# Context in six pieces a batch, the last group's sums kept on chip, one share of the down weights turned ahead

**Profiler page.** The page is one execution under the profiler, slowest core; times in us unless marked ns, Lnnn a source line. Parts: engine busy times, 40 slices in busy tenths (PEclk is TensorE's granted clock), DMA queues, the critical chain, the costliest instruction groups (busy, mean ns, idle before and its releaser), DMA issues. The chain is left out here.

```text
span 1597.0 us, 25675 instructions
## 1 busy us (share of the span) xinstructions
PE 1518.2 (95%) x10712; PEld 1027.0 (64%) x10712; DVE 984.1 (62%) x1548; ACT 746.0 (47%) x923; POOL 51.1 (3%) x71
## 2 busy tenths in 40 slices
PE   5999999898899989899989999899999999999998
PEld 5887333685433578433568433376888888888886
DVE  5553999585699595699685599655434333243333
ACT  4334899233699533699633699523212212112111
POOL 1000000100000100000100000000000000000000
PEclk9998999899799999799999899999999999999999
DMA  8342000643200443100442500270201001010002
GB/s 241 138 143 119 8 9 9 178 142 104 89 9 16 134 139 110 53 9 15 126 147 84 237 9 16 54 270 11 69 0 54 27 27 53 0 53 27 0 27 79
DMA packets 56252, 121.18 MB, mean 76 GB/s; under 512 B 15680, under 2 KB 35408, under 8 KB 51536
## 3 DMA queue, kind: packets, MB, share of 16 engines
q1 hardware_dynamic: 43440, 70.04, 12.9%
q0 software_dynamic: 12704, 49.61, 9.7%
HBM read 82.64 MB, written 36.96 MB: 75 GB/s over the span
## 5 line engine op out<-in xcount | busy, mean ns | idle before, releaser
L864 ACT ACTIVATE cx_probs<-cx_sc,proj_mbias 128x1024 f32<-128x1024 f32 (+1 forms) x416 | 442.7, 1114 | 43.0 <-PE cx_sc L1097 35.6
L995 DVE TENSOR_SCALAR cx_probs<-cx_probs 128x1024 f32<-128x1024 f32 (+1 forms) x416 | 270.1, 684 | 33.9 <-ACT cx_probs L864 32.5
L1097 PEld LDWEIGHTS cx_sc<-cx_q,cx_kt 32*128 32x128 f32 (+1 forms) x2496 | 104.4, 185 | 203.1 <-ACT cx_probs L864 185.7
L958 DVE TENSOR_TENSOR cx_padd<-cx_probs,cx_probs 128x1024 f32<-128x1024 f32 x192 | 233.8, 1218 | 1.4 <-DVE cx_probs L995 0.7
L1110 PE MATMUL cx_acc<-cx_probs,cx_vt 128*32 128x512 f32 (+1 forms) x1664 | 222.4, 607 | 3.8 <-DVE cx_probs L995 3.8
L1097 PE MATMUL cx_sc<-cx_q,cx_kt 32*128 32x512 f32 (+1 forms) x2496 | 208.0, 435 | 17.5 <-ACT cx_probs L864 14.1
L136 PE MATMUL cx_sc<-proj_cs,proj_wk 128*128 128x256 f32 (+1 forms) x1344 | 174.5, 291 | 18.0 <-DVE proj_cs L614 13.5
L136 PEld LDWEIGHTS cx_sc<-proj_cs,proj_wk 128*128 128x128 f32 x1344 | 170.1, 199 | 22.8 <-issue 16.7
L136 PE MATMUL cx_sc<-proj_wv,proj_cs 128*128 128x512 f32 (+1 forms) x624 | 164.2, 423 | 9.6 <-DVE cx_kt L939 9.6
L136 PEld LDWEIGHTS cx_sc<-proj_wv,proj_cs 128*128 128x128 f32 (+1 forms) x624 | 123.0, 200 | 42.6 <-DVE cx_kt L939 9.7
L1122 PE MATMUL cx_tot<-cx_padd,cx_ones 128*32 128x256 f32 x1536 | 120.8, 390 | 0.0
(11 more groups left out here) (233 smaller groups left out, 1699.0 us busy)
## 6 DMA issues: line engine op xcount, KB each, us to landing
proj_raw<-in_ctxT SPq DMA_DIRECT2D x24, 512.0 KB, 4.2
scr_q<-cx_q SPq DMA_DIRECT2D x3, 2048.0 KB, 8.2
cx_wo<-scr_wo POOLq DMA_DIRECT2D x3, 2048.0 KB, 13.1
scr_xs<-cx_xs POOLq DMA_DIRECT2D x3, 2048.0 KB, 6.8
cx_q<-scr_q SPq DMA_DIRECT2D x3, 1536.0 KB, 11.0
cx_qxt<-in_x SPq DMA_DIRECT2D x4, 1024.0 KB, 9.4
scr_c<-cx_ob SPq DMA_DIRECT2D x16, 256.0 KB
cx_fl<-in_wdT POOLq DMA_DIRECT2D x4, 1024.0 KB, 7.7
```

What stands on the lines that cost most here:

```text
L864: nc.scalar.activation(prob(N)[0:r], sc[n % NSC][0:r], ACT.Exp, bias=mbias[0:r, b, t:t + 1], scale=SCALE).then_inc(exp_done, 1)
L958: nc.vector.tensor_tensor(padd[z][(g * QP + j) % 2][:], prob(2 * i + z)[:], prob(2 * i + 2 + z)[:], ALU.add).then_inc(added[z], 1)
L995: nc.vector.tensor_scalar(prob(N)[0:r], prob(N)[0:r], LOW, HIGH, ALU.max, ALU.min).then_inc(clip_done, 1)
L1097: last = nc.tensor.matmul(sc[(2 * i + h // 2) % NSC][0:r, h % 2], kt[own, z, c, t * P:t * P + r], q[own, y, c], start=n == 0, stop=n == 2)
```

**Starting point.**

| | before |
|---|---|
| time, median of 3 (lowest to highest) | 1597.52 us (1591.58 to 1601.28) |
| profiled execution, its time and its span | 1598.8 us, 1597.0 us |
| mean granted TensorE clock | 0.965 |
| TensorE busy | 1518.2 us (95%) |
| TensorE weight loads | 1027.0 us (64%) |
| VectorE busy | 984.1 us (62%) |
| ScalarE busy | 746.0 us (47%) |
| DMA, moved and mean rate | 121.18 MB, 76 GB/s |

**Computes.**

```python
# attention (attn), inputs layernorm(x), ctx, mask
q, k, v = proj(hs, Wq, bq), proj(ctx, Wk, bk), proj(ctx, Wv, bv)
scores = clip(einsum('bhsd,bhtd->bhst', q, k) / sqrt(32), -50, 50)
scores = clip(where(attend, scores, -10000.0), -50, 50)
probs = softmax(scores)
c = einsum('bhst,bhtd->bhsd', probs, v)          # heads joined: (B, S, H)
delta = clip(residual_scale, 0, 0.3) * (c @ Wo.T + bo)
delta = layernorm(delta) * gamma + beta
# feed-forward (ffn), inputs layernorm(x)
x = fwht(x * SU_ug) / 64
x = silu(x @ W_gate.T * s_gate) * (x @ W_up.T * s_up)
x = fwht(x * SU_dp) / 64
x = x @ W_down.T * (Wscale_dp * 64)
# the whole
x = x + attn(layernorm(x), ctx, mask)
x = x + ffn(layernorm(x))
```

**Change tried.** The 1601 context rows are cut into six pieces, the last of three tiles (322 columns). The raw context has one buffer instead of two, and each load waits until the piece before is split. The values and sums of the last group of heads stay on chip (`ob`, `os`); the sums are inverted where they lie, in four parts of 128 columns; only three groups go through memory. Quarter 1 of the down weights is loaded at the start, put through its eight half stages of VectorE in the second piece of batch 0, stored, and loaded back turned for batch 1. In the chain, transposes and rotation come in the fifth piece, the statistics are cut in two functions, and batch 1's scaling of the second share stands ahead of the keys. ScalarE runs one tiny activation ahead of the exponentials and ahead of the feed-forward. At the start the first context piece is loaded and split ahead of the key weights.

```diff
-FROM = list(range(0, TT, PIECE))
+FROM = list(range(0, TT - 1, PIECE))
 NP = len(FROM)
-WMAX = PIECE * P
-WIDTH = [min(WMAX, TE - t * P) for t in FROM]
+END = FROM[1:] + [TT]
+WIDTH = [min(e * P, TE) - t * P for t, e in zip(FROM, END)]
+WMAX = max(WIDTH)
...
     def load(self, sp, io, b, p):
...
-        sp.dma_start(self.raw[n % 2][:, :, 0:w],
-                     io["ctxT"][b, :, t0:t0 + w].rearrange("(c p) t -> p c t", p=P)).then_inc(self.raw_in[n % 2], 16)
+        at_least(sp, self.c_lo, n)
+        sp.dma_start(self.raw[:, :, 0:w], io["ctxT"][b, :, t0:t0 + w].rearrange("(c p) t -> p c t", p=P)).then_inc(self.raw_in, 16)
...
+    def warm_up(self, nc, act, function):
+
+        act.wait_ge(self.warm_set, 1)
+        at_least(act, self.warmed, self.warmups)
+        nc.scalar.activation(self.warm[:, 1:2], self.warm[:, 0:1], function).then_inc(self.warmed, 1)
+        self.warmups += 1
...
+    def last_recips(self, nc, dve, b, k):
+
+        cols = slice(k * P, (k + 1) * P)
+        nc.vector.reciprocal(self.os[:, cols], self.os[:, cols]).then_inc(self.last_step, 1)
+
     def normalise(self, nc, dve, r, b):
-        dve.wait_ge(self.early_in, (b + 1) * (1 + self.EARLY) * 16)
-        for c in range(HC):
-            if c == self.EARLY:
-                dve.wait_ge(self.late_in, (b + 1) * 2 * 16)
+        dve.wait_ge(self.heads_in, (b + 1) * (1 + self.BOUNCED) * 16)
+        for c in range(self.BOUNCED):
             nc.vector.tensor_tensor(r.ca[:, c], r.ca[:, c], r.rb[:, c], ALU.mult).then_inc(self.c_done, 1)
+        dve.wait_ge(self.last_step, (b + 1) * S // P)
+        nc.vector.tensor_tensor(r.ca[:, self.BOUNCED], self.ob[:], self.os[:], ALU.mult).then_inc(self.c_done, 1)
...
-                        if c == 1 and 1 <= p < NP - 1:
+                        if c == 1 and p < NP - 1 and (b or p):
                             proj.split_lo(nc, dve, b, p + 1)
...
-                        if b and p == 0 and c == 2:
-                            chain.recips(nc, dve, b - 1, HC - 1)
+                        if b and p == 0 and c < 2:
+                            chain.last_recips(nc, dve, b - 1, 2 + c)
                         if b and p == 1:
                             down.butterfly(nc, dve, FIRST_TURN[b], HC + c)
-                        if b == 1 and p in (3, 4):
-                            down.butterfly(nc, dve, SECOND_TURN, (p - 3) * HC + c)
...
+                    if p == 1:
+                        for o in range(down.OPS // 2):
+                            down.butterfly_ahead(nc, dve, o)
                     qu.query_lo(nc, dve, p - 1)
+                    if p == 1:
+                        for o in range(down.OPS // 2, down.OPS):
+                            down.butterfly_ahead(nc, dve, o)
...
+                def later_piece(b, p):
+
+                    if p == 0:
+                        dve.wait_ge(tot_out, b * HC)
+                        dve.wait_ge(acc_out, b * HC)
+                        for k in range(2):
+                            chain.last_recips(nc, dve, b - 1, k)
...
+                    if p == 3:
+                        chain.residual_sum(nc, dve, room, b - 1)
+                    if p == 4 and b == 1:
+                        down.scale(nc, dve, SECOND_TURN)
+                    if p == 5:
+                        chain.rotated_lo(nc, dve, room, b - 1)
+                    keys_lo(b, p)
...
```

More of the change, by code:

```diff
@@ L383 @@
     PARTS = 4
+    AHEAD = 1
     IC = INTER // P
@@ L402, in load_consts, with load_ahead, store_ahead, columns @@
         eng.dma_start(self.su[:], io["su_dp"]).then_inc(self.consts_in, 16)
-    def load(self, eng, io, part):
+    def load_ahead(self, eng, io):
+        eng.dma_start(self.ahead_fl, self.columns(io)).then_inc(self.ahead_in, 16)
+    def store_ahead(self, eng, scr):
+        eng.wait_ge(self.ahead_step, self.OPS)
+        eng.dma_start(scr["ahead"], self.ahead_fl).then_inc(self.ahead_out, 16)
+    def columns(self, io, part=AHEAD):
+        return io["wdT"].rearrange("(c p) n -> p c n", p=P)[:, :, part * self.FW:(part + 1) * self.FW]
+    def load(self, eng, io, scr, part):
         at_least(eng, self.stored, part * 32)
-        eng.dma_start(self.fl, io["wdT"].rearrange("(c p) n -> p c n", p=P)[:, :, part * self.FW:(part + 1) * self.FW]).then_inc(self.loaded, 16)
+        if part == self.AHEAD:
+            eng.wait_ge(self.ahead_out, 16)
+        eng.dma_start(self.fl, scr["ahead"] if part == self.AHEAD else self.columns(io, part)).then_inc(self.loaded, 16)
     def store(self, eng, scr, part):
@@ L465, with __init__ @@
     ORDER = list(range(1, B)) + [0]
[L467 to L472, removed]
+    def __init__(self, m, q, qslab, banks, chain, proj):
+        self.wraw = [m.at(f"wraw{i}", [P, HC, H], qslab + i * FULL * 4)[:] for i in range(2)]
+        self.targets = [proj.wk, proj.wv]
         self.q, self.banks, self.ident, self.bk = q, banks, chain.ident, proj.bk
@@ L637, in context @@
         q = m.at("q", [P, 2, HC, S], qslab, F32R)
+        sc = [m.ps(f"sc{i}", [P, 2, S]) for i in range(NSC)]
+        acc, tot = m.ps("acc", [P, S]), m.ps("tot", [P, S])
+        kv = [sc[0][:, 0], sc[0][:, 1], sc[1][:, 0], sc[1][:, 1]]
+        banks = [sc[2][:, 0], sc[2][:, 1], acc[:], tot[:]]
+        VT = H * 4
+        down = DownWeights(m, qslab, (vslab + (TT - 8) * VT, vslab + (TT - 4) * VT), banks, chain.had)
+        qu = Queries(m, q, qslab, banks, chain, proj)
         slab = m.slab("slab", Room.SIZE)
@@ L642, in context @@
         ob, os = (m.at(n, [P, S], slab + (sum(BUFS) + 4) * HEADS + i * S * 4)[:] for i, n in enumerate(("ob", "os")))
[L643 to L646, removed]
+        chain.ob, chain.os, chain.ob_at = ob, os, slab + (sum(BUFS) + 4) * HEADS
+        room = Room(m, slab, banks, Room.BESIDE)
+        qu.place(m, slab)
         wraw, ws = m.at("wraw", [P, HC, H], slab + 4 * FULL * 4)[:], m.at("ws", [P, 2, HC, H], slab, F32R)[:]
         ugw, ugs = m.at("ugw", [P, 2, HC, GC * P], slab + 5 * FULL * 4)[:], m.at("ugs", [P, 2, 2, HC, GC * P], slab + 2 * FULL * 4, F32R)[:]
-        qu = Queries(m, q, qslab, slab, room.banks, chain, proj)
-        down = DownWeights(m, qslab, room.banks, chain.had)
         pads, q_in = m.sem("pads"), m.sems("q_in", 2)
@@ L710, in first @@
                 def first():
+                    proj.load(sp, io, 0, 0)
                     qu.load_weights(sp, io, 0)
-                    proj.load(sp, io, 0, 0)
                     qu.load_consts(sp, io)
@@ L735, in _ @@
                         for p in range(2, NP):
-                            piece(b, p)
-                        query(b)
+                            proj.load(sp, io, b, p)
                     else:
@@ L740, in _ @@
                     if b + 1 < B:
-                        piece(b + 1, 0)
-                        piece(b + 1, 1)
+                        proj.load(sp, io, b + 1, 0)
+                    if b:
+                        query(b)
+                    if b + 1 < B:
+                        proj.load(sp, io, b + 1, 1)
                     else:
                         hand_over()
-                    for c in range(HC):
+                    for c in range(chain.BOUNCED):
                         store(b, c)
-                        if (b, c) != (B - 1, HC - 1):
-                            chain.load_sums(sp, scr, b, c)
-                            chain.store_recips(sp, scr, b, c)
             @block.gpsimd
             def _(pool):
+                nc.gpsimd.memset(chain.warm[:], 1.0).then_inc(chain.warm_set, 1)
                 nc.gpsimd.memset(ones[:], 1.0).then_inc(pads, 1)
                 nc.gpsimd.memset(proj.maski[:], 0).then_inc(pads, 1)
+                nc.gpsimd.memset(proj.raw[:, :, T - FROM[NP - 1] * P:], 0.0).then_inc(pads, 1)
                 def mask(b):
@@ L765, in beside @@
                     pool.wait_ge(scores_done, (b + 1) * PAIRS_B)
-                    down.load(pool, io, first)
+                    down.load(pool, io, scr, first)
                     pool.wait_ge(sums_done, (b + 1) * HC * SUMS)
                     pool.wait_ge(values_done, (b + 1) * STEPS)
-                    pool.wait_ge(stored, (b * HC + chain.EARLY) * STORES * 16)
-                    chain.load_early(pool, scr, room, b)
+                    chain.load_heads(pool, scr, room, b)
                     chain.load_wo(pool, scr, room, b)
-                    pool.wait_ge(stored, (b + 1) * HC * STORES * 16)
-                    chain.load_late(pool, scr, room, b)
                     chain.load_rows(pool, io, room, b)
@@ L830, in values_out @@
                 def values_out(b, p):
-                    for t in range(FROM[p], min(FROM[p] + PIECE, TT)):
+                    for t in range(FROM[p], END[p]):
                         n = rows_of(t)
                         act.wait_ge(v_done, b * TT + t + 1)
+                        if b == 0 and t == TT - 8:
+                            act.wait_ge(down.ahead_step, down.OPS)
```

(88 more changed lines are left out.)

242 lines of the change are left out of this document (110 added, 132 removed).

**Forecast.** The prediction took TensorE to bound the kernel, with gains in its waits, narrow matmuls and slow stretches behind both. Its terms summed 20 + 16 + 15 + 8 + 3 - 12 = 50 us, so 1548 us, between 1530 and 1570.

**Outcome.** The edit saved 4.2% of the run time.

The changed kernel takes 1529.99 us (median of 4 runs, 1528.32 to 1531.03) against 1597.43 us: the ratio is 0.958, 95% interval 0.9549 to 0.9611, or 67.4 us less. The profiled execution has a span of 1528.7 us, 68.3 less than before, and a mean granted TensorE clock of 0.992, where it was 0.965.

A forecast was written before the change was run, and what follows sets the result against it.

The forecast's parts named there:

- the narrow piece: Each batch's 48 key matmuls of 66 columns, taken into the piece before: 20 us saved, plus 16 behind them.
- the warm activations: Behind the keys, clock kept up and table loaded ahead: values 2.5, first scores 1.5 us a batch, 16 in all.
- The last group's sums on chip: Early in batches 1 to 3, VectorE waits for sums from memory: 5 of some 8 us each saved, 15.
- the handover: Wait of 3.00 us before the last output projection, and its slow start, shorten: 3 us saved.
- The turn ahead: Batch 1's 6.88 us wait for the second share goes, its eight additions moving to batch 0: 8 us saved.
- The counter-term of 12 us: New waits from one raw buffer, chain in one piece less, second share's scaling ahead of batch 1's keys: about 12 us.
- The strongest case against: Single raw buffer makes each of 16 later pieces wait some 4 us, clock falling each time: about 1602 us; slower 0.02.

The follow-up runs named there:

- run 36: No run label: 36 values stand between narrow keys and scores in the changed kernel with its last key matmuls cut into 256 and 66 columns; 1560.38 us.

**Why the prediction was nearly right, and too careful.**

The forecast was 1548 us, between 1530 and 1570, faster by over 1% with 0.92. Measured were 1529.99 us: the direction held, and so did the main mechanism; the time lies on the range's lower edge. I had summed 50 us; 67.4 came, and 12 of the 17 us between them are a loss that I had subtracted and that did not come. The kernel is bound by TensorE, and the time came out of its narrow matmuls, its waits and the slow stretches behind both.

**The main cause is that the seventh piece of 66 columns is gone.** With only its narrow matmuls put back into the changed kernel, it took 1560.38 us in place of 1529.99: 30.4 of the 67.4 us. A key matmul of 66 columns starts 137 to 147 ns after the one before it in the kernel before, one of 256 columns 120. Both come with a load of 128 columns of weights of their own, 48 of them whatever the width; that these loads set the pace is my reading. Beside this 4.4 us a batch, the granted clock fell behind the narrow stage to 0.76 to 0.84, with TensorE busy all the time, and in batch 2 the 36 value matmuls took 12.0 us, not 9.4. The Trainium skill ("TensorE: Matmul & The Clock Gate", section "LDWEIGHTS") has a weight load cost its columns divided by 1.2 ns: an estimate from that page is 107 ns for 128 columns. The trace agrees as a lower bound: where the narrow stage ran at a granted clock of 1.00, in the kernel before with only the quarter of the down weights turned ahead, it took 5.7 us for 48, 118 ns each. The record of a single load is 192 ns long there, so the loads overlap in the records. I had put the narrow piece at 20 us of matmuls and 16 of clock and table, 36 together; putting the narrow matmuls back and taking the warm activations out cost 30.4 and 5.7. The step of the narrow matmuls held: 18 us in their own stage for my 20, and a lower clock behind them. That the two together meet 36 so closely is luck, as the paragraph on the warm activations shows.

**The last group's sums on chip.** I gave 15 us for the openings of batches 1 to 3, where VectorE waited for the last sums, and 3 for the handover from attention to the feed-forward. With the last group sent through memory again the changed kernel took 21.5 us more; in its trace the projections of batches 1 to 3 are 9.3 longer, the last attention stage 3.1 and the feed-forward 6.3. Together the two terms fit, but the split was wrong. In the openings VectorE no longer waits 11.54 us for the sums, but a new wait took its place: the third piece's load, which the single raw buffer lets start late and which took 13.3 to 13.9 us to land beside 3.5 MB for the output projection. With the sums through memory the same load was issued 12.7 us later in batch 1, when those had landed, and took 4.0. TensorE waits 1.7 to 2.4 us for it in each batch, with twelve slow values behind it in batches 2 and 3 (4.62 and 4.31 us, not 3.04), and 1.9 to 2.2 us, where it was 0.8 to 1.1, ahead of the output projection. No run gave the second raw buffer back, so its price is read from the trace alone. From the first keys to the output projection the three batches take 31.8, 32.4 and 32.0 us, where it was 35.6, 34.8 and 35.0: 9.2 us, not 15.

**The handover is the gain that was mis-sized most:** 3 us forecast, 9.5 measured up to the last output projection (40.0 us against 30.5), and 1.7 more in that projection (4.61 us, now 2.88). I read only the wait of 3.00 us and the slow matmuls at its end. Ahead of it stood 2.96 us at the boundary of the two blocks (now 1.12), first matmuls at the low clock (4.58 us, now 2.97), and 2.90 us for the first Silu with its table load (now 1.62), with slow matmuls behind it (4.61, now 3.02). With the last sums through memory the same way took 36.0 us, 5.4 more than in the changed kernel, and the boundary's 2.95 us came back; without the warm activations it took 33.4, 2.9 more. So the sums on chip give over half of the 9.5 us, and the table loaded ahead of the Silu most of the rest. Why the boundary is shorter is argued only: the engine that issues the stores had to see the last group's out before the block could end.

**The turn ahead:** 8 us forecast for turning a quarter of the down weights in batch 0 and not in batch 1. In the trace it is 9.2 (6.88 of wait and 2.3 of slow rotation); by itself, in the kernel before, it was worth 6.4 us, with an interval from 2.6 to 9.6. The eight additions in batch 0 cost nothing.

**The warm activations,** one tiny activation that has the table loaded ahead, were part of a term: 1.5 us a batch for the first scores. Without them the changed kernel takes 5.7 us more, but not where I had put it. TensorE waits 2.55 us for the first exponentials of batch 0 again, in place of 1.27; in the other three batches that wait is only 0.05 to 0.07 us longer. In the feed-forward, where I had counted nothing for a table, 3.7 us came back. So that this size was met is luck. The Trainium skill ("ScalarE activation tables: per-element evaluation and per-set limits", section "What a function is on this engine") has two functions of different sets one table load of 1283 ns apart. The trace agrees on the load: it takes 1.28 us, and the exponential starts 0.01 us behind it.

**The counter-term of 12 us failed, and it is the largest miss of the sum.** I charged new waits for the single raw buffer, the chain packed into one piece less and the second share's scaling ahead of the keys, on top of a gain for the openings that I had already cut from 8 to 5 us a batch. From the output projection to the last piece, rotations left out, the batches take as long as before to within 0.4 us (1.7 in batch 2, where the output projection ran at the low clock for a while). Only the raw buffer is seen to cost something, and that is already in the 9.2 us of the openings.

The four parts, each measured by itself, come to 30.4 + 21.5 + 5.7 + 6.4 = 64.0 us, and the earlier start to 2.3: of 67.4 us little is left. Each of the four is uncertain by several us, so the balance is no proof that nothing else counts.

What stays open is a part of attention. Its stages became 11.8 us shorter; taking out the warm activations gave back 5.5, the boundary is 1.8, and the narrow matmuls put back cost there only 1.0. Of the 3.5 that are left, 1.9 have a place in the trace: in batches 1 and 2 of the kernel before, a split of the next batch's context stood on ScalarE between the last values and the table load, and the wait for the first exponentials was 2.20 us, where it is 1.25 or 1.26 without the warm activations but with the split moved ahead. The clock is the other candidate. Over the first 14 us of the scores it was 0.63 in batches 0 to 2 of the kernel before, and 0.88 in batch 3, where no such split stood there; with the narrow matmuls alone put back it was 1.00, 1.00 and 0.76. So those matmuls alone do not bring the old clock back there. In the kernel before just twelve values stand between the narrow keys and the scores, in that run 36; this or the longer wait may explain it, but no run took them apart.

The strongest case against was a load that comes late for each of the 16 later pieces and costs some 4 us each. It exists in kind: it came for one piece in each of batches 1 to 3, and the wait was 1.7 to 2.4 us.

**What to carry to other kernels.**

When a tiled loop ends in a sliver, weigh the sliver's matmuls by their number and not by their columns: putting 66 columns into the piece before saved 4.4 us of 11.9 a batch, and about half as much again by the clock behind it. A small result that makes a round trip through memory costs every engine whose fixed order places it between other work; keeping it on chip was worth 21.5 us here, in places where the totals by engine showed nothing. When a table load is moved ahead, look for all its places: here the one in front of the feed-forward stood for 3 to 4 of the 5.7 us. And when a buffer is given up to make room, look at what else is being moved at the moment when its load can now start.

**What the runs showed of the hardware.**

The granted clock fell while TensorE was busy without a gap. In the kernel before it was 0.80 to 0.86 during the 48 matmuls of 66 columns and 0.55 to 0.65 in the values behind them. With these matmuls put back into the changed kernel it was 0.92 to 1.00 during the key stage and 0.76 to 0.84 in the values of batches 1 to 3. In the changed kernel, with 322 columns, keys and values had 1.00. At a granted clock of 1.00, 48 matmuls of 66 columns took 5.7 us and 48 of 256 columns 5.8.

A 512 KB load of the context took 12.2 to 14.8 us to land when it was issued beside 3.5 MB of other loads, and 3.8 to 4.3 us when it was issued after them.
